# A recurrence and an attention layer on one core: the residual added in attention, keys turned a body ahead, one more readout on VectorE

**Profile.** One profiled execution on the slowest core, in us unless ns is written; L12 is line 12 of the kernel. 1 busy time (PEld: TensorE's weight loads), 2 busy tenths in 40 slices (PEclk: granted clock), 3 DMA queues, 4 the chain that ended last, 5 costly groups with the idle time before them and its releaser, 6 DMA issues. The chain is left out here.

```text
span 5057.1 us, 75222 instructions
## 1 busy us (share of the span) xinstructions
PE 4449.8 (88%) x21856; PEld 3181.9 (63%) x21856; DVE 4197.5 (83%) x5075; ACT 3086.4 (61%) x7493; POOL 3938.8 (78%) x1861
## 2 busy tenths in 40 slices
PE   7798988888888888888888988888877999999997
PEld 4666666666666666666666666666654655655654
DVE  2999999999999999999999999999984665665654
ACT  2777777777777767777777777777652333333332
POOL 0999999999999999999999999999981222222222
PEclk8999999999999999999999999999978999999999
DMA  5111111112211111111211111111102111111111
GB/s 189 44 51 54 55 53 51 52 60 68 68 51 52 57 51 53 52 59 60 71 57 52 55 53 53 52 52 62 60 25 77 50 40 54 40 40 54 40 40 44
DMA packets 117994, 284.78 MB, mean 56 GB/s; under 512 B 15905, under 2 KB 21281, under 8 KB 117090
## 3 DMA queue, kind: packets, MB, share of 16 engines
q1 hardware_dynamic: 117602, 280.13, 16.8%
HBM read 245.35 MB, written 34.73 MB: 55 GB/s over the span
## 5 line engine op out<-in xcount | busy, mean ns | idle before, releaser
L646 POOL TENSOR_TENSOR dbu<-du,bc 128x1024 f32<-128x1024 f32 x1024 | 2411.6, 2389 | 114.7 <-DVE du L584 114.7
L407 ACT ACTIVATE dA<-dt,c_A 128x256 f32<-128x256 f32 x4096 | 1754.4, 468 | 609.2 <-DVE hC L547 483.2
L613 DVE TENSOR_TENSOR_SCAN hS<-dA,dbu 128x512 f32<-128x512 f32 x1024 | 1209.8, 1208 | 168.8 <-PE Y L288 114.8
L657 POOL TENSOR_TENSOR hS<-hS,bc 128x1024 f32<-128x1024 f32 x512 | 1223.8, 2390 | 22.8 <-DVE hS L613 22.8
L613 DVE TENSOR_TENSOR_SCAN dA<-dA,dbu 128x512 f32<-128x512 f32 x1024 | 1205.0, 1211 | 25.4 <-ACT dA L407 18.4
L288 PEld LDWEIGHTS Y<-c_ident,hC 128*128 128x128 f32 x4096 | 484.5, 144 | 284.8 <-DVE hC L547 188.0
L288 PE MATMUL Y<-c_ident,hC 128*128 128x128 f32 x4096 | 555.9, 280 | 121.5 <-DVE hC L547 117.9
L547 DVE TENSOR_TENSOR hC<-dA,bc 128x1024 f32<-128x1024 f32 x512 | 626.6, 1224 | 22.4 <-DVE dA L613 5.7
L329 PE MATMUL side<-c_in_w,xnF 128*128 128x512 f32 x1024 | 537.3, 651 | 119.7 <-DVE u L576 80.0
L346 PE MATMUL side<-xnF,c_in_w 128*128 128x256 f32 x2048 | 491.2, 384 | 81.5 <-DVE zs L568 49.0
L288 PE MATMUL Y<-c_ident,hS 128*128 128x128 f32 x4096 | 542.3, 276 | 15.9 <-POOL hS L657 15.9
(11 more groups left out here) (124 smaller groups left out, 5841.2 us busy)
## 6 DMA issues: line engine op xcount, KB each, us to landing
bc<-b_scratch SPq DMA_DIRECT2D x256, 512.0 KB, 4.1
x_in<-in_x SPq DMA_DIRECT2D x32, 512.0 KB, 5.2
gb<-gate_scratch SPq DMA_DIRECT2D x64, 256.0 KB, 4.1
xres<-in_x SPq DMA_DIRECT2D x64, 256.0 KB, 3.6
x_scratch<-xres SPq DMA_DIRECT2D x64, 256.0 KB, 2.0
p_x_in<-x_scratch SPq DMA_DIRECT2D x32, 512.0 KB, 4.0
p_xr<-x_scratch SPq DMA_DIRECT2D x32, 512.0 KB, 4.1
out<-p_xr SPq DMA_DIRECT2D x32, 512.0 KB, 3.1
```

Of the source, the lines that this page charges most:

```text
L407: last = act.activation(dA[:, q % A_RING, e, :], dt[j % 2][:, e, :], ACT.Exp, scale=C["A"][:, 2 * j + e, n:n + 1])
L613: dve.tensor_tensor_scan(out.rearrange("p e t -> p (e t)"), dA[:, q % A_RING, :, :].rearrange("p e t -> p (e t)"), dbu[(q // 2) % B_RING][ ...
L646: gps.tensor_tensor(dbu[p % B_RING][:, :, :, :], du[j % 2][:, :, :].unsqueeze(1).broadcast_to([P, 2, 2, GT]), bc[:, 0, n:n + 2, :].unsquee ...
L657: gps.tensor_tensor(h, h, bc[:, 1, n:n + 2, :].unsqueeze(2).broadcast_to([P, 2, 2, GT]), ALU.mult).then_inc(hcP_done, 1)
```

**Starting point.**

- median of 3 runs: 5054.49 us (5052.17 to 5054.73)
- the profiled execution: 5058.92 us, its span 5057.1 us
- busy, share of the span: PE 88%, DVE 83%, ACT 61%, POOL 78%
- granted TensorE clock, mean: 0.969
- moved by DMA: 284.78 MB, 56 GB/s on the mean

**Reference program.**

```python
# layer 0
shift, scale, gate = split(silu(c) @ ada_w.T + ada_b, 3)
xn = layernorm(x) * (1 + scale) + shift
x_in, z = split(xn @ in_proj_w.T, 2)            # 1024 channels each
u  = silu(conv4(x_in)); dt_r, B, C = split(u @ x_proj_w.T, [64, 80])
dt = softplus(dt_r @ dt_proj_w.T + dt_proj_b)
h  = h * exp(dt * A) + (dt * u) * B              # 16 states a channel, over 128 steps
y  = (sum_n h * C + u * D) * silu(z)
x1 = x + gate * (y @ out_proj_w.T)               # the residual of this change
# layer 1, on x1
q, k, v = layernorm(x1) @ Wq, Wk, Wv (+ biases); k masked
q = softmax(q, in a head); k = softmax(k, over time)
y = q @ (k^T v)                                  # 16 heads of 32
h = silu(layernorm(y) * (1 + scale2) + shift2) @ film_out_W + b
out = x1 + h
```

**Patch.** Four edits.

1. **Readouts.** `KINDS` becomes one string for each quarter. The first three stay; the last is `GDGDDGDD`: VectorE reads out pairs 1, 3, 4, 6, 7, GpSimd pairs 0, 2, 5. A group now has 17 D pairs and 15 G pairs; `D_BASE` and `G_BASE` number them, and the accumulation points get a list for five and one for three.
2. **The residual leaves mamba.** O is copied by ScalarE from PSUM to `oS`, two units after its last part, and stored to DRAM (`o_scratch`). The multiplication with the gate, the addition, and the loads of gate and x are gone from mamba.
3. **The residual in attention.** For each group SyncE loads o, gate and x (three DMAs of 512 KB as they land), GpSimd multiplies and adds in two operations of 128x1024 at the head of its body, and x1 goes from there to the statistics and is stored for the reload.
4. **Keys.** TensorE turns the keys of group g+1 at the end of body g, each half behind a film product or a queries product, in place of at the start of body g+1; ScalarE copies them between the two exps of queries. The turning of the queries moves between the two keys products.

```diff
-KINDS = "GGDGDGDD"
-D_ACC = [8, 11, 15, 17]
-G_ACC = [7, 10, 14, 17]
+KINDS = ["GGDGDGDD", "GGDGDGDD", "GGDGDGDD", "GDGDDGDD"]
+D_ACC = {4: [8, 11, 15, 17], 5: [6, 10, 11, 15, 17]}
+G_ACC = {4: [7, 10, 14, 17], 3: [7, 12, 17]}
...
@@ mamba, SyncE: residual() goes, keep() stores O
-            sp_wait(sp, x1_done, n)
-            sp.dma_start(gb[:, :], io["gate"][bass.ds(n, 1), :].rearrange("b d -> (b d)").partition_broadcast(P)).then_inc(gate_loaded, 16)
-            sp_wait(sp, x1_stored, n * 16)
-            sp.dma_start(xres[:, :], io["x"][bass.ds(n, 1), :, :].rearrange("b t d -> (b t) d")).then_inc(xres_loaded, 16)
...
+            sp_wait(sp, og_done, gq * GB + b + 1)
+            sp.dma_start(io["o"][bass.ds(gq * GB + b, 1), :, :].rearrange("b t d -> (b t) d"), oS[b][:, :]).then_inc(o_stored[b], 16)
@@ mamba, ScalarE
+            elif kind == "O":
+                wait(act, o_stored[j], 16 * own)
+                act.activation(oS[j][:, :], src[:, :], ACT.Copy).then_inc(og_done, 1)
@@ mamba, VectorE
-            elif kind == "O":
-                wait(dve, gate_loaded, own * 32 + 16 * (j + 1))
-                dve.tensor_tensor(gb[:, :], src[:, :], gb[:, :], ALU.mult).then_inc(og_done, 1)
@@ mamba, GpSimd
-                        wait(gps, og_done, n + 1)
-                        wait(gps, xres_loaded, n * 16 + 16)
-                        gps.tensor_tensor(xres[:, :], xres[:, :], gb[:, :], ALU.add).then_inc(x1_done, 1)
@@ attention, SyncE
+        def load_x(sg):
+            sp.dma_start(o_in[:, :, :], io["o"][bass.ds(sg * GB, GB), :, :].rearrange("b t d -> t b d")).then_inc(s["x_loaded"], 16)
+            sp.dma_start(g_in[:, :, :], io["gate"][bass.ds(sg * GB, GB), :].partition_broadcast(P)).then_inc(s["x_loaded"], 16)
+            sp.dma_start(x0[:, :, :], io["x"][bass.ds(sg * GB, GB), :, :].rearrange("b t d -> t b d")).then_inc(s["x_loaded"], 16)
...
-            if S:
-                sp_wait(sp, s["ln1_done"], sg * GB)
-                sp.dma_start(x_in[:, :, :], io["x1"][bass.ds(sg * GB, GB), :, :].rearrange("b t d -> t b d")).then_inc(s["x_loaded"], 16)
             if isinstance(g, int) and g == -2:
+                load_x(0)
                 load_weights()
...
+            if S:
+                sp_wait(sp, s["x1_done"], sg + 1)
+                sp.dma_start(io["x1"][bass.ds(sg * GB, GB), :, :].rearrange("b t d -> t b d"), x_in[:, :, :]).then_inc(s["x1_stored"], 16)
+                if not (isinstance(g, int) and sg + 1 >= NG):
+                    load_x(sg + 1)
             if Cc:
+                sp_wait(sp, s["x1_stored"], c * 16 + 16)
...
@@ attention, GpSimd, head of the body
+            if S:
+                wait(gps, s["x_loaded"], sg * 48 + 48)
+                gps.tensor_tensor(o_in[:, :, :], o_in[:, :, :], g_in[:, :, :], ALU.mult).then_inc(s["gated"], 1)
+                wait(gps, s["gated"], sg + 1)
+                wait(gps, s["ln1_done"], sg * GB)
+                wait(gps, s["x1_stored"], sg * 16)
+                gps.tensor_tensor(x_in[:, :, :], o_in[:, :, :], x0[:, :, :], ALU.add).then_inc(s["x1_done"], 1)
@@ attention, TensorE
+            def turn_keys(b):
+                wait(pe, s["es_done"], a * 2 + 2)
+                wait(pe, s["f_done"], c * 2 + (b + 1))
+                for k in range(KD):
+                    last = pe.transpose(banks[0][b][:, k * P:(k + 1) * P], k_e[:, k, b * P:(b + 1) * P], ident)
+                last.then_inc(f["ET"], 1)
...
             if Cc:
                 film_product(1)
             if A:
+                turn_keys(0)
                 queries(1)
+                turn_keys(1)
@@ attention, ScalarE, end of the body; the same copies at its head go
+                def keep_keys(b):
+                    wait(act, f["ET"], a * 2 + (b + 1))
+                    wait(act, f["AT"], g * 2 + (b + 1))
+                    act.activation(kT[:, b, :], banks[0][b][:, :], ACT.Copy).then_inc(s["kT_done"], 1)
+
+                exp_queries(0)
+                keep_keys(0)
+                keep_keys(1)
+                exp_queries(1)
```

More of the change, by code:

```diff
@@ L278, in _ @@
         over_groups(sp, body)
-        sp.wait_ge(x1_stored, 16 * NG * GB)
+        for b in range(GB):
+            sp.wait_ge(o_stored[b], 16 * NG)
     @block.tensor
@@ L503, in body @@
                         copy_dt(j, bank[bk], go + d)
-                    if kind in ("XN", "XI", "XP") and q == end + A_AFTER[kind] - off:
+                    if kind in ("XN", "XI", "XP", "O") and q == end + A_AFTER[kind] - off:
                         simple(kind, j, bank[bk], go + d, (of + d) % 2)
@@ L615, in body @@
                                            0.0, ALU.mult, ALU.add).then_inc(scan_done, 1)
-                    if KINDS[p] == "D" and half == 1:
-                        readout(g, j, D_PAIRS.index(p))
+                    if KINDS[j][p] == "D" and half == 1:
+                        readout(g, j, D_PAIRS[j].index(p))
                 for j in range(4):
@@ L740, in over_groups @@
             peeled(g)
-        with eng.Fori(0, NG - 4) as i:
+        with eng.Fori(0, NG - 5) as i:
             body(i + 2, True, True, True, True)
-        for g in range(NG - 2, NG + 1):
+        for g in range(NG - 3, NG + 1):
             peeled(g)
@@ L796, in body @@
             a, c = g + 1, g - 1
-            if B:
-                for b in range(GB):
-                    wait(pe, s["es_done"], g * 2 + 2)
-                    wait(pe, s["f_done"], g * 2 + (b - 3))
-                    for k in range(KD):
-                        last = pe.transpose(banks[0][b][:, k * P:(k + 1) * P], k_e[:, k, b * P:(b + 1) * P], ident)
-                    last.then_inc(f["ET"], 1)
             if A:
@@ L831, in body, with keys @@
                     pe.wait_ge(s["w_in"], 16 * 11)
-                for j in range(2):
-                    wait(pe, s["xn_done"], a * 2 + 2)
-                    for e in range(2):
-                        for k in range(KD):
-                            m = (2 * j + e) * P
-                            last = pe.matmul(banks[1][j][:, e * GT:(e + 1) * GT], wk[:, k, m:m + P], xnF[:, k, :],
-                                             start=(k == 0), stop=(k == KD - 1))
-                    last.then_inc(f["K"], 1)
+            def keys(j):
+                wait(pe, s["xn_done"], a * 2 + 2)
+                for e in range(2):
+                    for k in range(KD):
+                        m = (2 * j + e) * P
+                        last = pe.matmul(banks[1][j][:, e * GT:(e + 1) * GT], wk[:, k, m:m + P], xnF[:, k, :],
+                                         start=(k == 0), stop=(k == KD - 1))
+                last.then_inc(f["K"], 1)
+            if A:
+                keys(0)
             if B:
@@ L844, in body @@
                     turn(banks[2][b], q[:, b, :]).then_inc(f["QT"], 1)
+            if A:
+                keys(1)
             def values(b):
@@ L885, in body @@
             sg, a, c = g + 2, g + 1, g - 1
-            if B:
-                for b in range(GB):
-                    wait(act, f["ET"], g * 2 + (b + 1))
-                    act.activation(kT[:, b, :], banks[0][b][:, :], ACT.Copy).then_inc(s["kT_done"], 1)
             if A:
```

88 lines of the change are left out of this document (41 added, 47 removed).

**Effect.** Faster: a run takes 1.3% less time than it did.

The changed kernel takes 4987.6 us (median of 4 runs, 4983.3 to 4988.0) against 5054.6 for the kernel before (5052.2 to 5055.1): a ratio of 0.987, interval 0.985 to 0.988. That is 67 us gained where 143 were forecast, and outside the forecast range of 4862 to 4965 us. The profiled execution took 4988.0 us, its span is 4985.1.

What follows compares the result with a forecast made beforehand. GpSimd was taken to bound the recurrence and TensorE attention. Gains of 106 (recurrence), 46 (attention bodies) and 2 (end), less 11 (attention's start), made 143 us: 5054.5 to 4911 us, range 4862 to 4965.

Steps and rivals of the forecast that it cites:

- the seam: Recurrence, between two groups: VectorE's waits for TensorE of 2.06 and 5.96 us were to shrink to none and 1.8.
- the alternation: Recurrence: the 2.06 and 5.96 us waits between groups take turns, because the loop runs two groups an iteration.
- the two copies on ScalarE: Recurrence: two 128x512 copies a group, 0.6 us each, costed at nothing; 1.2 us a group if not hidden.
- the gain of 3.1 us: Recurrence, between groups: VectorE's mean wait for TensorE was to fall from 4.0 to 0.9 us a group.
- 5.4 x 32: Recurrence gain if GpSimd alone bounds: 5.4 us a group over 32 groups, written as 170 us.
- (b): Attention: VectorE held across both new GpSimd operations, 1.5 us a body lost; 4957 us, 4980 with ScalarE copies unhidden; chance 0.17.
- 0.2 us of coupling: Recurrence: added to VectorE's 110.7 us a group for two nearly equal engines waiting for each other, giving 110.9.
- 0.15 us of each refill: Attention: TensorE's refill behind each of two removed waits, 0.15 us each, counted as gained in a body.
- the start: Start of attention: first keys product 11 us later, as the first residual and following work come after the weights.
- (a): Recurrence: GpSimd stays the only bound, gain up to 170 us, total 207, 4850 us; chance 0.17.
- (c): Attention: five transfers don't overlap, the reload of x1 lands late; body 46 us, 167 us slower, 5221 us; chance 0.03.
- (d): Recurrence: the wait between groups only moves to yz in full; 50 us gained, 5005 us; chance 0.06.

**Why the prediction was wrong.**

**The step that failed** is the seam: "of the 5.96 us one, 1.8 us remain", and from it "VectorE's chain is 114.2 - 3.1 - 0.4 = 110.7". I took every second seam's wait for one cause, TensorE's late accumulation, and let VectorE run on as soon as that was gone. It stood at the branch back of the loop, which I had named as the reason for the alternation without pricing it. VectorE's own restart (2.8 us before, 3.8 after) lay inside that wait, and TensorE's (3.9 and 5.5) caused most of it; behind the branch the side products and the decays are late too. Measured, 5.5 us remain at that seam, and a taken branch costs the changed kernel 5.1 to 5.4 us on the mean where the forecast left 1.8.

**A second step failed** with it: "VectorE gains one readout, 1.22 us of its own time". Counted in 17, the readouts of looped code start late, 1.1 us a group that had no term. A group came out at 113.9 to 114.0 us, 3.0 over the forecast: 1.7 by the branch, 1.3 by the groups away from it (111.3, where the forecast without its 0.9 for the seam has 110.0, as in straight code). In the recurrence that is 30 us gained for 106. The whole loop costs the changed kernel 110 us and the kernel before 20; in straight code the recurrence gains 117 us.

**Right:** the busy sums of both engines; the scans' wait for TensorE gone; large products unchanged; GpSimd no longer the only bound; the two copies on ScalarE without a price that shows. In straight code, where both failed steps are absent, a group is 110.0 us.

**Slips in the sums:** the gain of 3.1 us takes 4.0 as the mean of the two seams shown, while the whole stretch gave 3.7 a group. 5.4 x 32 is 173, not 170. In (b), two copies of 0.6 us in 32 groups add 38 us, so 4995 and not 4980. The 0.2 us of coupling and the 0.15 us of each refill rest on no row shown. None of them decides the miss.

**Attention:** every term of the body held within about a microsecond: body 35.99, wait 0.95, hF 0.24 us ahead of its weight load (forecast 1.5). Attention in all is 42 us shorter against 37; the start was 7 us later and not 11, 2.6 of that by the granted clock, which is luck.

**The rivals.** (a) fell with GpSimd's 38 idle us in 1000. (b) fell on the row at 4331.13: the mask conversion took 0.56 us and ended 0.15 us after GpSimd's first operation did (4331.54), before the second started at 4331.78. By the Trainium skill (SBUF, "Who interferes with whom") the two exclude each other; the trace agrees: the same conversion had a median of 0.29 us in the kernel before. The second operation did not keep VectorE out, but it waits for a semaphore of the first, which leaves 0.24 us between them; only the row at 4419.84 shows the same with a second operation right behind. (c) fell: xr landed 9.6 us after the x1 store was issued, where 20.5 us were its price. (d), with a chance of 0.06, came nearest in time (50 us of gain for 67) and named the right place and TensorE's restart. In the loop VectorE's own stop stands in front of the wait at yz that it describes; with VectorE's list straight that wait appears, 3.69 us.

A rule on the branch stood in the Trainium skill (Runtime: NRT & Kernel Launch, "Instruction fetch mechanics"): a taken branch to a place outside the window of instructions at hand makes the sequencer fetch before it goes on. The stops of 2.5 to 6.2 us right behind the taken COMPARE_BRANCHes of the changed kernel agree with it, and so does who stops: ScalarE, VectorE and TensorE, with 596, 618 and over 2000 instructions of the trace in an iteration, but not GpSimd and SyncE, with 183 and 115, which went on after 0.3 us each time. That the stops are fetches no run here shows, and the section gives no duration for them.

**What to carry to other kernels.**

A wait at a loop's seam has as many causes as engines that branch there; look at the loop's own line, each engine's COMPARE_BRANCH and what follows it, before counting a wait as removable. An engine's restart hidden in a wait appears when the wait is removed, and restarts of two engines cover each other, so try taking away both before judging either. Writing a list out takes away more than its branch: compare groups away from the branch too, or what is spread over the groups is counted as restart. In a loop, renumbering what an engine waits for can cost it time in every group, in pieces that the view of waits leaves out. And a step that shifts work between two engines near the bound has to be judged with the loop it will run in: the same readout was worth 41 us in straight code and nothing in the loop.

**What the runs showed of the hardware.**

- At the 13 taken branches of the changed kernel VectorE's sequencer stopped for 2.9 to 3.8 us, ScalarE's for 2.5 to 2.8, TensorE's for 4.3 to 6.2; GpSimd's and SyncE's, with short lists, for 0.3. The branch that was not taken took TensorE's 0.08 us.
- A taken branch cost the changed kernel 5.1 to 5.4 us, whether it came every two groups or every four. TensorE's restart alone cost 5.3 us, VectorE's alone about 2.6.
- A register operation right ahead of a readout cost VectorE about 0.09 us each time (idle 0.123 us in place of 0.035), 1.1 us a group; the 121 to 127 others a group of the kernel before cost nothing that shows in such pieces.
- With GpSimd alone full the whole loop cost 20 us, with VectorE near the bound too 110.
- A VectorE `tensor_scalar` issued beside a GpSimd operation ended 0.15 us after that operation: 0.56 us, for a median of 0.29 of the same one in the kernel before.
- The profile puts an engine's stop behind a branch down to whichever semaphore its next instruction names: GpSimd at 2056.73, ScalarE in the run with TensorE straight.
- Straight code, 35 bodies a list in place of 9, cost nothing that shows: 4877.0 us with two lists unrolled, 4878.0 with all.
